# Expert tiles of a Mamba-attention-MoE block: the reciprocal deviation on ScalarE and VectorE instead of GpSimd, a reordered ScalarE loop, 39 tiles for 40

**Profile.** How to read it: one execution, slowest core, us unless ns; L and a number is a source line. 1 busy time by engine, 2 the same in 40 slices (tenths; PEclk the granted TensorE clock), 3 DMA queues, 4 the chain that set the end, 5 groups by cost and what they waited for, 6 DMA issues and landing times. The chain is left out here.

```text
span 863.6 us, 12257 instructions
## 1 busy us (share of the span) xinstructions
PE 630.5 (73%) x2817; PEld 378.7 (44%) x2817; DVE 693.7 (80%) x1386; ACT 429.7 (50%) x912; POOL 633.6 (73%) x446
## 2 busy tenths in 40 slices
PE   3577696895995896886986667369999981499870
PEld 1322232433433333334334223247787871488760
DVE  4598999999999999999989999117888865077772
ACT  1757465465564564573583542025455430377741
POOL 3769799699798798798897898133667664057876
PEclk9889998998898998997998998769999965799995
DMA  6434444354343353344343440031232402576620
GB/s 173 160 111 150 146 145 151 98 158 149 125 153 129 130 173 122 131 153 146 122 153 129 148 132 4 21 74 43 63 105 69 143 32 93 178 235 223 214 96 19
DMA packets 60325, 107.91 MB, mean 125 GB/s; under 512 B 12824, under 2 KB 34662, under 8 KB 60274
## 3 DMA queue, kind: packets, MB, share of 16 engines
q1 hardware_dynamic: 56882, 100.43, 36.2%
q0 software_dynamic: 2816, 6.37, 2.1%
q10 hardware_dynamic: 576, 0.53, 0.2%
HBM read 83.00 MB, written 11.63 MB: 110 GB/s over the span
## 5 line engine op out<-in xcount | busy, mean ns | idle before, releaser
L348 POOL TENSOR_TENSOR hc<-hb,cR 128x1024 f32<-128x1024 f32 x128 | 299.7, 2352 | 58.0 <-DVE hb L620 55.1
L735 PE MATMUL pY<-hc,ident 128*128 128x512 f32 x512 | 257.1, 641 | 52.5 <-POOL hc L348 48.7
L456 ACT ACTIVATE pA<-delta,aneg 128x512 f32 (+1 forms) x256 | 174.0, 691 | 168.4 <-DVE hb L620 156.0
L735 PEld LDWEIGHTS pY<-hc,ident 128*128 128x128 f32 x512 | 99.5, 202 | 201.6 <-issue 115.4
L620 DVE TENSOR_TENSOR_SCAN hb<-pA,bt 128x512 f32<-128x512 f32 x144 | 167.3, 1203 | 0.3
L620 DVE TENSOR_TENSOR_SCAN hb<-pA,btp 128x512 f32<-128x512 f32 x112 | 135.6, 1211 | 10.4 <-ACT pA L456 9.3
L341 POOL TENSOR_TENSOR btp<-dtu,bR 128x1024 f32<-128x1024 f32 x56 | 131.8, 2354 | 5.7 <-ACT dtu L422 5.7
L608 DVE TENSOR_TENSOR bt<-pU,bR 128x1024 f32<-128x1024 f32 x72 | 86.3, 1199 | 1.2 <-ACT dtu L422 1.2
L694 PE MATMUL pre<-xnT,wtap 128*128 (+1 forms) x128 | 63.4, 644 | 3.2 <-DVE delta L574 2.1
L1160 ACT ACTIVATE a_pr<-a_pS,a_nmx 128x128 f32<-128x128 f32 x128 | 34.7, 382 | 33.2 <-DVE a_nmx L1253 33.2
L1703 ACT ACTIVATE m_hT<-m_pH,m_w1s 128x128 f32<-128x128 f32 x160 | 43.5, 382 | 11.1 <-PE m_pH L1742 10.9
(11 more groups left out here) (199 smaller groups left out, 1078.1 us busy)
## 6 DMA issues: line engine op xcount, KB each, us to landing
bR<-bc_rows SPq DMA_DIRECT2D x64, 512.0 KB, 4.7
cR<-bc_rows SPq DMA_DIRECT2D x64, 512.0 KB, 3.9
m_w1s<-w1x SPq DMA_DIRECT2D x40, 322.0 KB, 2.9
m_rows<-ysort SPq DMA_DIRECT2D x40, 130.0 KB, 2.8
x_grouped<-x SPq DMA_DIRECT2D x64, 32.0 KB, 1.8
a_xg<-x_grouped SPq DMA_DIRECT2D x16, 128.0 KB, 2.1
w1x<-in_L_ffn_W SPq DMA_DIRECT2D x8, 256.0 KB, 3.3
w<-in_L_ffn_W SPq DMA_DIRECT2D x8, 256.0 KB, 3.9
```

The lines of the kernel that those rows point to most:

```text
L348: nc.gpsimd.tensor_tensor(hc[:, n % HCB], hb[:, n % 4], cR[:, n // 2 % RQ, n % 2].unsqueeze(1).to_broadcast([P, H, L]), ALU.mult).then_inc ...
L456: nc.scalar.activation(pA[:, h], at(delta, i, off=h * L), ACT.Exp, scale=aneg[:, h, n:n + 1]).then_inc(s_a, 1)
L735: mm = nc.tensor.matmul(pY[:, h], ident[:], hc[:, n % HCB, h], start=(n == 0), stop=False)
```

**Starting point.**

| what | value |
|---|---|
| time, median of three runs | 867.22 us |
| time of the profiled execution | 865.33 us |
| its span | 863.6 us |
| expert pairs, first to last VectorE sum | 753.59 to 844.78 us |
| steady stretch 755 to 840 us: TensorE busy | 73.60 of 85.00 us, clock 0.98 |
| the same: VectorE, ScalarE, GpSimd busy | 65.52, 58.30, 61.26 us |
| VectorE's wait for L1603 ahead of L1659, all pairs | 14.4 us, 20 times |
| TensorE's wait for loaded rows ahead of L1732 | 5.7 us, 6 times |

**Task.**

```python
def _moe(x, Wg, W1, b1, W2, b2):
    xf = x.reshape(S * B, D)                 # 4096 tokens, D = 128
    idx = jnp.argmax(xf @ Wg.T, axis=-1)
    out = jnp.zeros_like(xf)
    for e in range(E):                       # E = 8, hidden width 512
        m = (idx == e)[:, None].astype(xf.dtype)
        out = out + m * (jax.nn.relu(xf @ W1[e] + b1[e]) @ W2[e] + b2[e])
    return out.reshape(S, B, D)
z = _layer_norm(y + _moe(y, ...), g2, be2)   # first norm: (v - mu) * rsqrt(var + 1e-5) * g + b
x = _layernorm(x + z)                        # last norm: no scale or shift
```

**Change tried.** GpSimd's power is replaced by a square root on ScalarE (`deviation`) and a reciprocal on VectorE (`rstd`). The cast of the row numbers moves from between the first sum and its statistics to the place behind `rg`. In ScalarE's loop the last normalisation stands ahead of the relus. The second sum `rb` has four buffers for two. The scatter runs three pairs behind, not four. The number of tiles used is 39 (`NG + E - 1`), so the last pair has one tile.

```diff
+    USED = NG + E - 1
+        sd = sb("m_sd", [P, 4])
-        rb = sb("m_rb", [P, 2, 2, DM])
+        rb = sb("m_rb", [P, 4, 2, DM])
+        def tiles(n):
+            return min(2, USED - 2 * n)
 # every "for k in range(2)" and whole-pair slice now goes by tiles(n)
...
         @block.gpsimd
-            def rstd(n):
-                pool.wait_ge(s_ve, 2 * n + 1 if n < NTP else 2 * NTP)
...
-                nc.gpsimd.tensor_tensor(rs[:, n % 2], ve[:], mhalf[:], ALU.pow).then_inc(s_rs, 1)
-            for n in range(NTP + 4):
+            for n in range(NTP + 3):
                 if n < NTP:
                     add_bias(n)
-                if 1 <= n <= NTP + 1:
-                    rstd(n - 1)
-                if n >= 4:
-                    scatter(n - 4)
+                if n >= 3:
+                    scatter(n - 3)
...
         @block.vector
             def first_norm(n):
...
-                if n >= OQ:
-                    dve.wait_ge(s_out[n % LQ], 32 * (n // LQ - 1))
-                nc.vector.tensor_copy(orow[:, n % OQ], rows[:, n % RL, :, XC]).then_inc(s_ix, 1)
                 dve.wait_ge(s_ra, n + 1)
                 if n >= 1:
-                    dve.wait_ge(s_rs, n)
+                    dve.wait_ge(s_sd, n)
...
+            def rstd(n):
+                dve.wait_ge(s_sd, n + 1)
+                if n >= 3:
+                    dve.wait_ge(s_fo, 2 * n - 4)
+                used = slice(0, 4 if n >= 1 else 2)
+                nc.vector.reciprocal(rs[:, n % 2, used], sd[:, used]).then_inc(s_rs, 1)
+                dve.wait_ge(s_rs, n + 1)
             def second_norm(n):
...
-                dve.wait_ge(s_rs, n + 1)
+                dve.wait_ge(s_rl[n % RL], rows_loaded(n))
+                if n >= OQ:
+                    dve.wait_ge(s_out[n % LQ], 32 * (n // LQ - 1))
+                nc.vector.tensor_copy(orow[:, n % OQ, 0:tiles(n)], rows[:, n % RL, 0:tiles(n), XC]).then_inc(s_ix, 1)
+                rstd(n)
                 if n >= 1:
                     last_shift(n - 1)
...
-                if n >= 2:
-                    dve.wait_ge(s_fo, 2 * n - 2)
+                if n >= 4:
+                    dve.wait_ge(s_fo, 2 * n - 6)
...
         @block.scalar
+            def deviation(n):
+                act.wait_ge(s_ve, 2 * n + 1 if n < NTP else 2 * NTP)
+                if n >= 1:
+                    act.wait_ge(s_rs, n)
+                used = slice(0, 4 if n >= 1 else 2)
+                nc.scalar.activation(sd[:, used], ve[:, used], ACT.Sqrt).then_inc(s_sd, 1)
             for n in range(-2, NTP + 3):
                 if n + 2 < NTP:
                     pair_copy(n + 2)
+                if 1 <= n <= NTP + 1:
+                    deviation(n - 1)
+                if n >= 3:
+                    final(n - 3)
                 if 0 <= n + 1 < NTP:
                     relu(n + 1)
-                if n >= 3:
-                    final(n - 3)
```

More of the change, by code:

```diff
@@ L1496, in sem @@
             return ctx.enter_context(nc.semaphore(name))
-        mhalf = sb("m_mhalf", [P, 4])
+        sd = sb("m_sd", [P, 4])
         rows = sb("m_rows", [P, RL, 2, ROW])
@@ L1519, in build_moe @@
         s_gate = sem("m_gate_passed")
-        s_k = sem("m_consts")
         s_rl = [sem(f"m_rows_loaded{k}") for k in range(RL)]
@@ L1533, in build_moe @@
         s_rs = sem("m_rstd")
+        s_sd = sem("m_deviation_ready")
         s_rg = sem("m_scaled")
@@ L1541, in build_moe @@
         block = ctx.enter_context(nc.Block())
+        def tiles(n):
+            return min(2, USED - 2 * n)
         def rows_loaded(n):
-            return 32 * (n // RL) + 32
+            return 32 * (n // RL) + 16 * tiles(n)
         def w1_loaded(n):
-            return 32 * (n // LQ) + 32
+            return 32 * (n // LQ) + 16 * tiles(n)
         def two_pairs(table, n, engine, limit):
@@ L1566, in load @@
                     sp.wait_ge(s_rb, n - RL + 1)
-                for k in range(2):
+                for k in range(tiles(n)):
                     sp.dma_start(rows[:, n % RL, k], ysort_d[bass.ds(rs_of[k], P), :]).then_inc(s_rl[n % RL], 16)
@@ L1584, in _ @@
         def _(pool):
-            nc.gpsimd.memset(mhalf[:], -0.5).then_inc(s_k, 1)
-            nc.gpsimd.memset(ve[:], 1.0).then_inc(s_k, 1)
-            pool.wait_ge(s_k, 2)
             def add_bias(n):
@@ L1593, in add_bias @@
                     pool.wait_ge(s_ra, n - 1)
-                nc.gpsimd.tensor_tensor(yb[:, n % 2], rows[:, n % RL, :, 0:DM], w1s[:, n % LQ, :, B2:B2 + DM],
+                nc.gpsimd.tensor_tensor(yb[:, n % 2, 0:tiles(n)], rows[:, n % RL, 0:tiles(n), 0:DM],
+                                        w1s[:, n % LQ, 0:tiles(n), B2:B2 + DM],
                                         ALU.add).then_inc(s_yb, 1)
-            def rstd(n):
-                pool.wait_ge(s_ve, 2 * n + 1 if n < NTP else 2 * NTP)
-                if n >= 2:
-                    pool.wait_ge(s_rb, n - 1)
-                if n >= 3:
-                    pool.wait_ge(s_fo, 2 * n - 4)
-                nc.gpsimd.tensor_tensor(rs[:, n % 2], ve[:], mhalf[:], ALU.pow).then_inc(s_rs, 1)
             def scatter(n):
@@ L1607, in scatter @@
                 pool.wait_ge(s_ix, n + 1)
-                pool.wait_ge(s_fo, 2 * n + 2)
+                pool.wait_ge(s_fo, 2 * n + tiles(n))
                 if n >= LQ:
@@ L1616, in scatter @@
                         oob_is_err=False).then_inc(s_out[n % LQ], 16)
-            for n in range(NTP + 4):
+            for n in range(NTP + 3):
                 if n < NTP:
                     add_bias(n)
-                if 1 <= n <= NTP + 1:
-                    rstd(n - 1)
-                if n >= 4:
-                    scatter(n - 4)
+                if n >= 3:
+                    scatter(n - 3)
             for q in range(LQ):
-                pool.wait_ge(s_out[q], 32 * len(range(q, NTP, LQ)))
+                pool.wait_ge(s_out[q], sum(16 * tiles(n) for n in range(q, NTP, LQ)))
         @block.vector
         def _(dve):
-            dve.wait_ge(s_k, 2)
             def stats(n, src, st, s_st, mv, s_mv, ve_of):
-                for t in range(2):
+                for t in range(tiles(n)):
                     nc.vector.bn_stats(st[:, t], src[:, t]).then_inc(s_st, 1)
-                dve.wait_ge(s_st, 2 * n + 2)
+                dve.wait_ge(s_st, 2 * n + tiles(n))
                 dve.sem_inc(s_gate, 1)
-                for t in range(2):
+                for t in range(tiles(n)):
                     nc.vector.bn_aggr(mv[:, t], st[:, t]).then_inc(s_mv, 1)
-                dve.wait_ge(s_mv, 2 * n + 2)
-                nc.vector.tensor_scalar(ve_of, mv[:, :, 1], EPS, None, ALU.add).then_inc(s_ve, 1)
+                dve.wait_ge(s_mv, 2 * n + tiles(n))
+                nc.vector.tensor_scalar(ve_of, mv[:, 0:tiles(n), 1], EPS, None, ALU.add).then_inc(s_ve, 1)
             def first_norm(n):
@@ L1645, in first_norm @@
                 dve.wait_ge(s_yb, n + 1)
-                nc.vector.tensor_tensor(ra[:], pO[n % 2][:, 0:2 * DM].rearrange("p (k d) -> p k d", k=2), yb[:, n % 2],
-                                        ALU.add).then_inc(s_ra, 1)
-                if n >= OQ:
-                    dve.wait_ge(s_out[n % LQ], 32 * (n // LQ - 1))
-                nc.vector.tensor_copy(orow[:, n % OQ], rows[:, n % RL, :, XC]).then_inc(s_ix, 1)
+                nc.vector.tensor_tensor(ra[:, 0:tiles(n)],
+                                        pO[n % 2][:, 0:tiles(n) * DM].rearrange("p (k d) -> p k d", k=tiles(n)),
+                                        yb[:, n % 2, 0:tiles(n)], ALU.add).then_inc(s_ra, 1)
                 dve.wait_ge(s_ra, n + 1)
                 if n >= 1:
-                    dve.wait_ge(s_rs, n)
-                stats(n, ra, sta, s_sta, mva, s_mva, ve[:, 0:2])
+                    dve.wait_ge(s_sd, n)
+                stats(n, ra, sta, s_sta, mva, s_mva, ve[:, 0:tiles(n)])
+            def rstd(n):
[5 more added lines that the diff above has]
+                dve.wait_ge(s_rs, n + 1)
             def last_shift(n):
@@ L1662, in second_norm @@
             def second_norm(n):
-                for t in range(2):
+                for t in range(tiles(n)):
                     nc.vector.scalar_tensor_tensor(rg[:, t], ra[:, t], mva[:, t, 0:1], g2b[:], ALU.subtract,
                                                    ALU.mult).then_inc(s_rg, 1)
-                dve.wait_ge(s_rs, n + 1)
+                dve.wait_ge(s_rl[n % RL], rows_loaded(n))
[3 more added lines that the diff above has]
+                rstd(n)
                 if n >= 1:
                     last_shift(n - 1)
-                dve.wait_ge(s_rg, 2 * n + 2)
-                if n >= 2:
-                    dve.wait_ge(s_fo, 2 * n - 2)
+                dve.wait_ge(s_rg, 2 * n + tiles(n))
+                if n >= 4:
+                    dve.wait_ge(s_fo, 2 * n - 6)
                 dve.sem_inc(s_gate, 1)
-                for t in range(2):
```

(19 more changed lines are left out.)

**After the run.** Faster: a run takes 1.1% less time than it did.

The changed kernel takes 858.9 us, the median of five runs (855.0 to 859.3), beside 867.57 us for the kernel before (864.74 to 869.63, five runs). The ratio is 0.9892, with a 95% interval of 0.9861 to 0.9923. The profiled execution took 858.88 us, its span is 857.0 us.

The account below looks back on a forecast made before the run. VectorE was taken to bound the expert stage. 7.8 us from its turns, 3.5 at the end and 1.2 from the single tile gave 12.5, taken as 11.7: 855.5 us, 8 times in 10 between 851 and 861.

Parts of the forecast that it names:

- 0.39 us a turn: Expert stage, VectorE's turn: period falls from 4.8 to about 4.4 us, 0.39 on 20 pairs, 7.8 us won.
- The pace is VectorE's: Expert stage: VectorE sets the pace, sums every 4.79 us; TensorE about 4.15 a pair, GpSimd 3.45, ScalarE 3.3.
- The cast, 0.3 us won by its place: VectorE's turn: the 0.49 us cast leaves the stretch between sum and statistics, which start some 0.3 us sooner.
- The square root, 0.1 us a pair: VectorE's turn: the 0.67 us wait for GpSimd goes, but cast (0.4) and reciprocal (0.17) nearly fill it; 0.1 won.
- the rivals: Rival theory on the changed kernel's 4.61 us pace: ScalarE's in-order square root or TensorE sets it; no chance given.
- The end, 3.5 + 1.2 us: After the last variance: shorter scatter queue, no power, 9.3 to about 5.7 us, 3.5 won; single tile saves VectorE 1.2.
- ScalarE's stop at the square root, 0.8 us kept back for it: ScalarE stops in order at the square root, holding relus behind it; gain taken as 11.7 us, not 12.5.
- The danger of a table load twice a pair: ScalarE: two 1.28 us table loads a pair, 3.3 to about 6.1 us, kernel some 890; chance of slower 0.05.

**Why the time was right and the sum behind it was not.**

The prediction was 855.5 us, 851 to 861; the kernel took 858.9 where it took 867.57 before. **The main cause of the 8.7 us: GpSimd's power and scatters hold up VectorE's turn and the end less than they did, and in the profiled executions the expert stage got 10.04 us shorter (105.06 to 95.02).** VectorE's sum starts each pair's turn; 5.24 us were won between the first and the last sum (91.19 to 85.95) and 4.80 behind the last one, up to the last scatter's issue (13.87 to 9.07). VectorE's wait for the power, 0.67 us a turn, is gone, though part of it was lost again; and five scatters follow the last variance where a power and six scatters did. Neither part hangs on one edit. With the power put back on GpSimd and all else as changed, the stage took 97.15 us; with the cast put back and all else as changed, 94.61.

That the time fell inside the range owes something to luck. The prediction counted 0.39 us a turn. The 16 turns that run beside scatters won 0.17 each (76.44 to 73.77 us), the three ahead of them 0.86 each (14.75 to 12.18), and the prediction did not tell the two apart. Its sum for the end came true, but only in part from what it named.

- **The pace is VectorE's: right for the changed kernel, half right for the one before.** In the changed kernel the chain that ended last runs through VectorE for 8% of the span, and VectorE waits for hardly anything. Before, GpSimd held 4% of the span in that chain and VectorE 0%: VectorE waited 0.67 us a turn for GpSimd's power, and GpSimd 0.44 us for VectorE's variance. The pace of 4.79 us was that of the round through both.
- **The cast, 0.3 us won by its place: right alone, but not additive.** The cast was taken as 0.4 to 0.49 us of work. It is 0.16; the rest was the hold-up beside a scatter (in the kernel before, 0.34 to 0.49 us in the 15 turns with a scatter beside the cast, 0.16 in the other five). Moved alone in the kernel before, it brought the variance 0.27 us nearer to the sum (1.64 to 1.37), its 0.16 us fell into the wait for the power, of which 0.60 us stayed, and first to last sum took 87.53 us for 91.19. But put back in the changed kernel, it cost nothing there: 85.53 us against 85.95. So with the square root the place of the cast is worth nothing that shows.
- **The square root, 0.1 us a pair: wrong both ways.** This is the step of the prediction that failed. It filled the wait of 0.67 us that falls away with a cast of 0.4 and a reciprocal of 0.17, and saw no more to win. The two took 0.27 us together (804.20 to 804.47). Undisturbed, the turn fell to 4.03 us, 0.76 less than the 4.79 before. But without the wait for the power, GpSimd's add and scatters came to stand beside other operations of VectorE, a cost that the prediction put at nothing. In one turn the pair of `rg` operations, which scales the first sum, took 1.14 us for 0.60 and the variance 0.40 for 0.17; in the next the variance took 0.54. That gave back 0.58 us a pair: 4.61 on average.
- **The proof of that loss.** With only the last 8 pairs scattered, 15 periods averaged 4.09 us and the three behind the first scatter were 4.89, 4.42 and 4.81; `rg` went from 344 to 476 ns in the same run. With the bias add left out and all scatters kept, `rg` stayed at 345 ns and first to last sum took 81.87 us. TensorE or ScalarE's stop at the square root, the rivals, would have kept the slower pace in both.
- **Why the power looked dear and was not.** With the power put back on GpSimd and all else as changed, the kernel took 860.87 us, first to last sum 87.48. GpSimd then waits for the variance each turn, its add falls beside the statistics, and nothing is stretched. Behind the first three turns that kernel is even 0.6 us quicker (73.19 against 73.77); the square root's advantage of 1.5 us comes from the first three (12.18 against 14.29).
- **The end, 3.5 + 1.2 us: right in sum (4.80), not in its parts.** The prediction took three scatters, 3.9 us, off the 9.3 us between the last variance and the last scatter's issue, and the power with them; that leaves 5.4 us or less, not its 5.7. Measured were 6.1 us. Six scatters and a power followed the last variance before, five scatters follow it now, so one scatter fell away and not three; the power's 1.06 us and the waiting around it made up the rest of the 3.1 won. The other 1.7 lie between the last sum and the last variance (4.61 to 2.95). The single tile is 1.18 of them, against 1.2 forecast: with 40 tiles and four pairs of lag that stretch was 4.13 us. The parts do not add up either: with 40 tiles and four pairs of lag, but without the power, the end was 10.93 us for 13.87; with the power put back, but the shorter lag and 39 tiles, it was 9.67.
- **ScalarE's stop at the square root, 0.8 us kept back for it: not seen.** TensorE waited 8.2 us for relus in the changed kernel, but VectorE never waited for TensorE behind its first sum.
- **The danger of a table load twice a pair did not come.** (Its terms, 3.3 us and two loads of 1.28, add up to 5.9 us a pair, not 6.1.) One table load of 1.28 us stands at the stage's first square root, and none behind it. The Trainium skill (ScalarE: Activation LUTs, Table sets) says that cheap functions such as relu, copy and identity lie in every set. By that rule a single switch is due, and the trace agrees with one load in the stage.
- **What the sum left out: the way to the first sum.** It was taken as fixed, but this execution was 2.10 us later than the one before at the end of the routing, which sorts the tokens ahead of the expert stage, in code that is the same, and 1.48 later from there on. TensorE's granted clock was still 0.50 (1.2 GHz) from 748 to 754 us, where the execution before had 1.00 (2.4 GHz) from 748; the second group of up-projections took 3.62 us for 1.95. In the execution before the clock rose during the first such group, begun at 744.16; in this one only with the second, begun at 751.47. With the cast moved alone, where all up to the first sum is as before, the clock was at 0.50 until 752 as well. So nothing here ties it to the change; what sets it is open.

Why the turns of 4.42 and 4.80 us alternate was only read from the timeline. ScalarE's new order and the four buffers of the second sum were not tried by themselves. Together with the shorter lag and the 39 tiles they change first to last sum by 0.05 us where GpSimd takes the power (87.53 with the cast moved alone, 87.48 with the power put back in the changed kernel); what they do beside the square root is not shown.

**What to carry to other kernels.**

An operation that is long in the profile may be short work held up by a neighbour: compare its longest and shortest instances before its time enters a sum, since moving it moves the hold-up to another. A wait that is taken away can also have kept two engines in step; look at what the freed engine will run beside. Two changes to the same round are not to be added up: in the 16 turns beside scatters the cast's move alone won 3.65 us, the whole change without that move 2.93, and both together 2.67.

**What the runs showed of the hardware.**

In the changed kernel GpSimd's 128x256 add (0.75 us) held up VectorE's two-operand operation `rg` and its small variance add until it was done or nearly so: 0.34 us became up to 0.89, and 0.17 became 0.54. The statistics were not held up, 0.49 us for the pair beside the same add in the run with only the last 8 pairs scattered. The Trainium skill (SBUF — State Buffer, Who interferes with whom) says that VectorE and GpSimd share one port pair, that a VectorE instruction with two SBUF inputs contends with a GpSimd instruction that reads SBUF, and one with a single input outside the two-port modes does not. The trace agrees, with the `rg` operation and the statistics. The variance has a single input and was held up all the same; whether it runs in a two-port mode no run shows.

The power on 128x4 elements, 1.08 us on GpSimd, did not hold `rg` up: in the kernel with the cast moved alone `rg` ran beside it at 344 ns. The power reads SBUF too, so here the measurement parts from that rule: not every GpSimd instruction that reads SBUF holds `rg` up for its length.

A scatter's issue held up the cast in the kernel before (0.16 became up to 0.49), and in the changed kernel the variance (0.17 became 0.40, ending 0.14 us behind the scatter) when that began 0.71 us into the scatter's 0.97; another variance, in the kernel with the cast put back, began 0.48 us into a scatter's 0.99 and ran in 0.17.
